# Routing both expert passes in quarters from raw rows, the second inside the recurrence

### Which function is being tuned?

```python
def ffn(x):                                   # x: 4096 x 128
    probs = softmax(x @ Wr + br)              # 8 experts, the best one is taken
    gate, idx = max(probs), argmax(probs)
    mask = one_hot(idx, 8)
    pos = cumsum(mask, axis=0) * mask         # rank among the tokens of the same expert, from 1
    mask = mask * (pos < 512)                 # tokens past the capacity are dropped
    # rows are multiplied by the gate on the way in and on the way out
    expert_in[e, pos] = gate * x
    eo = relu(expert_in @ W1 + b1) @ W2 + b2
    return gate * eo[idx, pos]                # 0 for dropped tokens

x = hidden                                    # 2 x 2048 x 128
x = x + 0.5 * ffn(layernorm(x))
x = x + attention(layernorm(x))               # projections, conv, chunkwise delta rule, EMA, RMS norm, Wo
x = x + 0.5 * ffn(layernorm(x))
```

### What was edited?

Both passes now route in four quarters of 8 tiles. The router's matrix is centred once, so logits come from raw rows (first pass) or from the attention's input and output (second pass: a start from the turned rows, and eight more columns of the output projection). The scale and the offset of the layer norm, multiplied by the gate, travel with the raw row as two more columns, and VectorE applies them when the expert's rows are loaded. Ranks come from one matmul with a triangle on the quarter's one-hots and one with the running counts. A quarter's eight scatters start when its indices are written. In the second pass a routing step stands at fixed places of iterations 8 to 23 of VectorE's recurrence, which is written out instead of looped (16 to 23 are its tail); a quarter holds four tiles of either sequence, the first sequence's places run downwards and the second's upwards from the middle of 1024 rows per expert, and a window of 512 rows is chosen at the end from the first sequence's counts. The second pass has blank rows of its own, written at the start.

```diff
...
-    DI = D + 1
+    DI = D + 3
     SL = CAP // P
-    slots_d = nc.dram_tensor("expert_rows", [2 * N, DI], F32).ap()
+    NQ = 4
+    TQ = NT // NQ
+    BIG = 9728
+    slots_d = [nc.dram_tensor(f"expert_rows{k}", [BIG + N, DI], F32).ap() for k in range(2)]
     back_d = nc.dram_tensor("token_rows", [2 * N, D], F32).ap()
-    slots_v = slots_d[0:N, :].rearrange("(e p s) d -> e p (s d)", p=P, s=SL)
-    slot_ids = slots_d[0:N, :].rearrange("(e p s) d -> p e s d", p=P, s=SL)[:, :, :, D:DI]
     gate_d = nc.dram_tensor("gate_rows", [SG, 5 * H, 2 * 512], F32).ap()
...
+        def tiles_of(k, Q):
+
+            return [8 * Q + n for n in range(TQ)] if k == 0 else [l * NO + 4 * Q + j for l in range(B) for j in range(TQ // B)]
+        place_of = [{t1: Q * TQ + n for Q in range(NQ) for n, t1 in enumerate(tiles_of(k, Q))} for k in range(2)]
...
+            def fill_rows(k, row, e, done):
+
+                sp.dma_start(slots_d[k][row:row + CAP, :].rearrange("(p s) d -> p (s d)", s=SL), blank[e]).then_inc(done, 16)
             sp.wait_ge(zero_ready, 1)
             sp.wait_ge(sem("spare_ready"), 1)
             for e in range(E):
...
             for e in range(E):
-                sp.dma_start(back_v[:, SL * e:SL * e + SL, :], W[10][:, 0:SL * D].rearrange("p (s d) -> p s d", s=SL)).then_inc(sem("back_zeroed"), 16)
+                sp.dma_start(back_v[:, SL * e:SL * e + SL, :], W[10][:, SL * DI:SL * DI + D].unsqueeze(1).to_broadcast([P, SL, D])).then_inc(sem("back_zeroed"), 16)
             with nc.allow_non_contiguous_dma(reason="small"):
                 for n, (w, c) in enumerate(wsrc):
...
                     sp.dma_start(onw[CH * h:CH * h + CH, :], t["L0_attn_onorm_w"].rearrange("(d a) -> d a", a=1)).then_inc(w_in, 16)
+            for e in range(E):
+                for h in range(2):
+                    fill_rows(1, 2 * CAP * e + CAP * h, e, sem("zeroed_second"))
...
                         sp.wait_ge(s["returned"][e % 4], 16 * SL * (k * E // 4 + e // 4))
-                    sp.dma_start(XE[e % 4].rearrange("p s d -> p (s d)"), slots_v[e]).then_inc(s["rows_in"][e % 4], 16)
+                    first = windows[e] if k else CAP * e
+                    sp.dma_start(XE[e % 4].rearrange("p s d -> p (s d)"),
+                                 slots_d[k][ds(first, CAP), :].rearrange("(p s) d -> p (s d)", s=SL)).then_inc(s["rows_in"][e % 4], 16)
                 if k:
...
+                    sp.wait_ge(sem("first_kept"), 2 * NO)
+                    sp.wait_ge(sem("second_kept"), NO)
                 for e in range(4):
                     load_w1(e)
+                if k:
+                    sp.wait_ge(sem("windows_ready"), 1)
+                    windows = [sp.value_load(woff[0:1, e:e + 1], min_val=2 * CAP * e, max_val=2 * CAP * e + CAP) for e in range(E)]
                 sp.wait_ge(s["scattered"], 16 * NT)
...
                 s = ffn_sems(k)
-                if k == 0:
-                    pool.wait_ge(zeroed, 16 * E)
-                else:
-                    pool.wait_ge(sem("ids_reset"), 16 * E)
-                one(g.iota(token_ids, pattern=[[P, NT], [0, 1]], base=0, channel_multiplier=1))
-                for n in range(NT):
-                    pool.wait_ge(s["rows_ready"], n + 1)
-                    g.indirect_dma_start(slots_d, bass.IndirectOffsetOnAxis(ap=sidx[:, n:n + 1], axis=0),
-                                         XG[:, n, :], None).then_inc(s["scattered"], 16)
+                pool.wait_ge(zeroed if k == 0 else sem("zeroed_second"), 16 * E * (k + 1))
+                for Q in range(NQ):
+                    pool.wait_ge(s["rows_ready"], Q + 1)
+                    for n, t1 in enumerate(tiles_of(k, Q)):
+                        g.indirect_dma_start(slots_d[k], bass.IndirectOffsetOnAxis(ap=sidx[:, Q * TQ + n:Q * TQ + n + 1], axis=0),
+                                             X[:, t1, :], None).then_inc(s["scattered"], 16)
...
-            ffn_consts(1)
-
-
-            pool.wait_ge(sem("first_kept"), 2 * NO)
+            pool.wait_ge(sem("gram_banks"), 4 * SG)
+            pool.wait_ge(sem("sqq_ready"), SG)
+            pool.wait_ge(sem("k_chunked"), SG)
+            routing_consts(1)
+
...
+            def ranks(k, count, Q, out):
+
+                s = ffn_sems(k)
+                pe.wait_ge(s["onehot_ready"], count)
+                mm(out, early, oh, start=True, stop=False, skip_group_check=True)
+                mm(out, onesb, inc[Q % 2], start=False, stop=True, skip_group_check=True).then_inc(s["ranks_done"], 1)
+
+            def route_first():
+
+                centre_router()
+                turn_tokens(0)
+                for g in range(NG):
+                    if g + 1 < NG:
+                        turn_tokens(g + 1)
+                    logits(g)
+                    if g >= 3 and g % 2:
+                        if g == 3:
+                            pe.wait_ge(consts, 1)
+                        ranks(0, g // 2, g // 2 - 1, ps[g // 2 - 1][:, 0:TQ * E])
+                ranks(0, NQ, NQ - 1, ps[NQ - 1][:, 0:TQ * E])
+                pe.wait_ge(sem("ranks_taken"), NQ)
+                turn_weights()
+                pe.wait_ge(w_taken, NWT)
+
             def ffn(k):
                 s = ffn_sems(k)
-                pe.wait_ge(fw_in, 16 * 5 * (k + 1))
...
+                pe.wait_ge(fw_in, 16 * 3 * (k + 1))
 
                 def turn_rows(e):
-                    pe.wait_ge(s["rows_in"][e % 4], (k * E // 4 + e // 4) * 16 + 16)
+                    pe.wait_ge(s["rows_scaled"], (e + 1) * SL)
...
+            def start_logits():
+
+                pe.wait_ge(sem("proj_taken"), NP * SG)
+                for t1 in range(NT):
+                    b, c = t1 // NO, t1 % NO * P + KT - 1
+                    o = place_of[1][t1] * E
+                    last = mm(ps[0][:, o:o + E], XNT[:, b, c:c + P], wrc[:, :], start=True, stop=True)
+                last.then_inc(sem("lgx_done"), 1)
+            start_logits()
             join_first(SG - 1)
...
+            def proj_out(o, r, ranked=None):
                 pe.wait_ge(sem("on_ready"), o + 4)
                 pe.wait_ge(sem("attn_added"), o + 4)
+                if ranked is not None:
+                    ranks(1, ranked, 0, ps[5][:, B * PE_:B * PE_ + TQ * E])
                 for b in range(B):
-                    last = mm(ps[5][:, P * b:P * b + P], on[r][:, P * b:P * b + P], wo[:, :], start=True, stop=True)
+                    last = mm(ps[5][:, PE_ * b:PE_ * b + PE_], on[r][:, P * b:P * b + P], wo[:, :], start=True, stop=True)
                 last.then_inc(sem("wo_done"), 1)
...
+                    proj_out(i - 3, 1 - r)
 
             def hold_clock(n):
 
...
-                iteration(j * 2, 0)
-                iteration(j * 2 + 1, 1)
+                iteration(j * 2, 0, j)
+                iteration(j * 2 + 1, 1, j)
             norms(NO - 2, 0)
             proj_out(NO - 3, 1)
             norms(NO - 1, 1)
             proj_out(NO - 2, 0)
+            pe.wait_ge(sem("uw_taken"), NO + 1)
+            ranks(1, NO // 2 + 1, 2, ps[0][:, 0:TQ * E])
             proj_out(NO - 1, 1)
+            last_counts = inc[(NQ - 1) % 2].rearrange("p (g j) -> p g j", j=TQ // B)[:, :, TQ // B - 1]
+            pe.wait_ge(ffn_sems(1)["onehot_ready"], NO // 2 + 2)
+            mm(ps[1][:, TQ * E:TQ * E + E * B], onesb, last_counts, start=True, stop=True, skip_group_check=True)
+            ranks(1, NO // 2 + 2, NQ - 1, ps[1][:, 0:TQ * E])
...
+            def spread(k, Q):
+
+                s = ffn_sems(k)
+                act.wait_ge(s["var_ready"], Q + 1)
+                q = slice(Q * TQ, Q * TQ + TQ)
+                a(rstd[:, q], var[:, q], ACT.Abs_reciprocal_sqrt, bias=ceps[:, 0:1]).then_inc(s["y_ready"], 1)
+
+            def exponents(k, Q):
+
+                s = ffn_sems(k)
+                act.wait_ge(s["z_ready"], Q + 1)
+                a(ex, z, ACT.Exp).then_inc(s["exp_ready"], 1)
...
+            def moments(k, Q):
+
+                q = slice(Q * TQ, Q * TQ + TQ)
+                did(v.tensor_tensor(diff, st[:, q, 1], st[:, q, 4], ALU.subtract))
+                did(v.tensor_tensor(var[:, q], st[:, q, 2], st[:, q, 5], ALU.add))
+                did(v.tensor_tensor(mean[:, q], st[:, q, 1], st[:, q, 4], ALU.add))
+                dve_steps.wait(2)
+                did(v.scalar_tensor_tensor(out=diff, in0=diff, scalar=0.25, in1=diff, op0=ALU.mult, op1=ALU.mult))
+                dve_steps.wait()
+                v.scalar_tensor_tensor(out=var[:, q], in0=var[:, q], scalar=1.0 / D, in1=diff, op0=ALU.mult,
+                                       op1=ALU.add).then_inc(ffn_sems(k)["var_ready"], 1)
+
+            def refine(k, Q):
+
+                q = slice(Q * TQ, Q * TQ + TQ)
+                dve.wait_ge(ffn_sems(k)["y_ready"], Q + 1)
+                did(v.scalar_tensor_tensor(out=newton, in0=var[:, q], scalar=EPS_LN, in1=rstd[:, q], op0=ALU.add, op1=ALU.mult))
+                dve_steps.wait()
```

(299 more changed lines are left out.)

377 lines of the change are left out of this document (125 added, 252 removed).

### What did one profiled run look like?

One profiled execution on the slowest core, in us unless ns is written; L12 is line 12 of the kernel. 1 busy time (PEld: TensorE's weight loads), 2 busy tenths in 40 slices (PEclk: granted clock), 3 DMA queues, 4 the chain that ended last, 5 costly groups with the idle time before them and its releaser, 6 DMA issues. The chain is left out here.

```text
span 604.0 us, 19386 instructions
## 1 busy us (share of the span) xinstructions
PE 357.8 (59%) x8130; PEld 250.8 (42%) x8130; DVE 301.3 (50%) x957; ACT 165.6 (27%) x295; POOL 180.2 (30%) x213
## 2 busy tenths in 40 slices
PE   0762036603978967976986048899998670027600
PEld 0751024401434444445445045787887570015300
DVE  6697001109656746645844921477777586001105
ACT  1221012301792332242242012455453220002300
POOL 4037726760012132114114040000000017736760
PEclk9999998855998977976976559999999555558855
DMA  9911132314003023013014032000000001132319
GB/s 221 285 37 49 53 96 78 103 56 126 1 7 108 0 61 94 1 42 112 1 29 123 0 91 22 3 1 0 0 0 2 17 9 54 53 96 68 112 48 278
DMA packets 46853, 38.28 MB, mean 63 GB/s; under 512 B 13084, under 2 KB 38192, under 8 KB 46800
## 3 DMA queue, kind: packets, MB, share of 16 engines
q1 hardware_dynamic: 42704, 29.09, 17.8%
q0 software_dynamic: 4096, 8.43, 4.2%
HBM read 22.42 MB, written 15.07 MB: 62 GB/s over the span
## 5 line engine op out<-in xcount | busy, mean ns | idle before, releaser
L608 PE MATMUL bank<-XNT,cw 128*128 (+1 forms) x192 | 86.5, 607 | 3.2 <-issue 2.5
L437 POOL DMA_INDIRECT expert_rows<-XG,VKA x64 | 62.0, 969 | 80.2 <-DVE XG L1153 65.3
L444 POOL DMA_INDIRECT token_rows<-W x64 | 61.3, 957 | 43.2 <-DVE W L1180 24.6
L569 PE MATMUL bank<-ident,W 128*128 128x128 f32 x64 | 12.5, 327 | 78.0 <-DMA W<-expert_rows 78.0
L608 PEld LDWEIGHTS bank<-XNT,cw 128*128 128x128 f32 x192 | 36.7, 194 | 48.8 <-issue 47.7
L530 PE MATMUL bank<-ident,VKA 128*128 128x128 f32 x96 | 23.1, 391 | 52.1 <-DVE VKA L1211 24.4
L569 PEld LDWEIGHTS bank<-ident,W 128*128 128x128 f32 x64 | 8.7, 163 | 92.2 <-DMA W<-expert_rows 63.4
L530 PEld LDWEIGHTS bank<-ident,VKA 128*128 128x128 f32 x96 | 17.5, 214 | 57.0 <-DVE VKA L1211 26.6
L630 PE MATMUL bank<-KQ 32*32 32x64 f32 x1024 | 27.1, 288 | 15.7 <-DVE VKA L1278 14.2
L1180 DVE TENSOR_TENSOR W<-bank,XNT 128x512 f32<-128x512 f32 x8 | 5.5, 692 | 59.7 <-PE bank L582 59.7
L1180 DVE TENSOR_TENSOR W<-bank,VKA 128x512 f32<-128x512 f32 x8 | 5.5, 691 | 57.3 <-PE bank L582 57.3
(11 more groups left out here) (207 smaller groups left out, 810.3 us busy)
## 6 DMA issues: line engine op xcount, KB each, us to landing
W<-expert_rows SPq DMA_DIRECT2D x16, 258.0 KB, 2.7
XG<-token_rows SPq DMA_DIRECT2D x16, 256.0 KB, 4.9
W<-gate_rows SPq DMA_DIRECT2D x32, 128.0 KB, 2.8
MX<-gate_rows SPq DMA_DIRECT2D x64, 64.0 KB, 2.1
expert_rows<-XG SPq DMA_DIRECT2D x8, 258.0 KB, 7.2
X<-in_L_attn_hidden_states SPq DMA_DIRECT2D x4, 512.0 KB, 5.9
token_rows<-W SPq DMA_DIRECT2D x8, 256.0 KB, 5.9
out_x<-X SPq DMA_DIRECT2D x8, 256.0 KB, 3.4
```

The source lines that it names most:

```text
L437: g.indirect_dma_start(slots_d, bass.IndirectOffsetOnAxis(ap=sidx[:, n:n + 1], axis=0), XG[:, n, :], None).then_inc(s["scattered"], 16)
L444: g.indirect_dma_start(back_d, bass.IndirectOffsetOnAxis(ap=XE[e % 4][:, c, D:DI].bitcast(U32), axis=0), EO[e % 4][:, c, :], None).then_in ...
L569: last = tr(ps[e % 2][:, P * c:P * c + P], XE[e % 4][:, c, 0:D], ident[:, :])
L608: last = mm(ps[n % 4][:, :], cw[:, kind * KT + j, :], XNT[:, b, ds(s * 512 + j, 512)], start=j == 0, stop=j == KT - 1)
```

### How long did it take before?

| what | value |
|---|---|
| median of 3 runs | 607.98 us (607.09 to 611.27) |
| profiled execution: its own time, its span | 605.81 us, 604.0 us |
| busy share of the span: TensorE, VectorE, ScalarE, GpSimd | 59%, 50%, 27%, 30% |
| HBM read and written | 22.42 MB, 15.07 MB |
| scatters to expert rows and to token rows, GpSimd | 64 each, 62.0 and 61.3 us busy |
| VectorE busy from 330 to 470 us, and from 470 to 536 us | 87.75 and 30.26 us |

### What was expected?

GpSimd's scatter, with routing ahead of it, was taken to bound the kernel in the second FFN pass. Terms -44 - 15 + 19 = -40 us gave 568 us, 8 times in 10 between 554 and 584 us.

### Did it help?

The kernel now needs 5.2% less time.

The changed kernel takes 576.56 us (574.72 to 578.25, median of 4 runs) against 607.54 us: a ratio of 0.948, 95% interval 0.9436 to 0.9525, that is 31 us less. It is faster, by 9 us less than the 40 us of the prediction's sum. The profiled execution took 574.72 us, its span is 573.0 us.

A forecast was written before the change was run, and what follows sets the result against it.

The forecast's parts named there:

- the 40 us of the prediction's sum: Whole kernel: gains of 44 and 15 us less 19 us of costs, -40 us in sum.
- Second pass, forecast 44 us less: Second FFN pass behind the attention: 22.4 us left of 66.5 us, as three quarters are routed earlier; 44 us less.
- First pass, forecast 15 us less: First FFN pass: one quarter routed at about 24 us, GpSimd then stays fed; 15 us less.
- The scaling of the rows by the expert: Both FFN passes: the expert scales its first four row blocks before turning them; 1 us a pass, +2 us.
- 6 us for routing steps: Recurrence: about 1.8 us in each of eight iterations, within VectorE's slack on average, ahead of the state's update at places; +6 us.
- 3 for the matmuls of the ranks: The ranks' matmuls: +3 us.
- 5 in the tail: Attention's tail: the third quarter's steps share it; +5 us.
- VectorE's waits for TensorE: Within the recurrence: 16.8 + 18.6 us, 2.2 us in each of 16 iterations, slack for routing steps.
- 3 us for new constants: Ahead of the recurrence: new constants on GpSimd; +3 us.
- The sum of -44, -15 and +19: Whole kernel: second pass -44 us, first pass -15 us, all costs +19 us; -40 us.
- The other side that was named: Whole kernel: 29 us of steps lengthen the state chain, waits as much again, scatters 15 us late; 622 us, slower 0.03.
- The 4.3 MB of further blank rows: First scatters, in the case for a slower kernel: extra blank rows delay them by 15 us.

### Why was the prediction right in direction and its gain 9 us too high?

**The main cause.** The kernel became faster because the work behind the attention became shorter. From the start of the attention's last residual to the landing of the last scatter to expert rows it took 67.6 us before and 21.6 us after: 46 us less. The first pass added 16.7 us. Two things share the 46 us. With the routing steps moved behind the recurrence, so that all 32 scatters stand behind the last residual again, the same stretch took 42.4 us: 25 us less than before, as quarters of raw rows let the first scatter start 0.8 us after the residual's start instead of 26.0 us (the tail ahead of the residual took 4.8 us longer than before). The other 21 us are the 16 scatters, 1.26 us each, that start while the attention still runs. Their routing steps made the way to the last residual 8.5 us longer; the kernel took 586.05 us without this overlap and 569.78 us with it, on the same chip.

**Second pass, forecast 44 us less: right in size, not in composition.** The forecast had 10 us of routing for the last quarter, eight scatters and the landing behind the attention, 22.4 us in sum. The last quarter's routing took 7.0 us (from the end of the statistics at 482.98 us to its indices at 489.96 us), but none of it is on the chain: the third quarter's indices were written only at 481.99 us, its eight scatters covered the fourth quarter's routing, and the chain is sixteen scatters. Both readings come to nearly the same, which is luck: 20.7 us were left from the end of the statistics to the landing.

**First pass, forecast 15 us less: right.** The first scatter moved from 39.43 to 21.95 us, 17.5 us, and GpSimd stayed fed, one scatter every 1.28 us. The scaling of the rows by the expert, forecast at 1 us a pass, accounts for at most the 0.8 us here that were lost on the way (17.5 us were won at the first scatter, 16.7 at the first result) and 1.3 us in the second pass.

**Recurrence and tail, forecast 6 us for routing steps, 3 for the matmuls of the ranks and 5 in the tail, 14 us more: right in sum, in part by luck.** The tail grew by 5.1 us and the 16 iterations by 8.2 us, 13.3 in sum. But only the eight iterations from 8 to 15 carry routing, and these took 50.1 us instead of 43.9, 6.2 us more where 9 were forecast. The way through iterations 0 and 1, where nothing is routed, took 3.1 us more; the kernel before, with 26 idle instructions put into TensorE's program, took 2.8 us more there, so the place of TensorE's code (below) can make most of it. The forecast also let part of the steps vanish in VectorE's waits for TensorE, 35.4 us or 2.2 us for each iteration. One wait of 9.2 us among them lies ahead of the first iteration, so only 26.2 us, 1.6 for each, were there; 22.9 us stayed, and VectorE was busy 14.2 us longer in a stretch 13.3 us longer. The preparations between the spans and the recurrence, forecast at 3 us for new constants, took 3.3 us; 1.7 us of it is seen as VectorE's wait for GpSimd's last constant, and where the rest went was not shown.

**The step that failed: the stretch between counted as unchanged.** The sum of -44, -15 and +19 carried the first pass's gain whole through the spans of projection and solution to the end. It was not: 16.7 us ahead of them, 3.0 us behind. TensorE's code there is the same, but it lies 26 instructions further on. Where its loop over the spans jumps back, the trace of the changed kernel shows two loads of code, from 222.25 and from 225.25 us, against one before the change, from 234.91 us; between them one weight load gets through, then the engine idles for 2.68 us, and then the rest comes. The gaps at the two jumps are 4.92 and 4.42 us instead of 1.30 and 1.18, and the projections behind them take 22.3 us instead of 20.9; the granted clock stood at 0.50 behind the first gap, 1.00 before the change.

That the place of the code does this was shown by moving it. 26 idle instructions in the kernel before the change, which put its loop at the place that it has after it, made that kernel 12.9 us slower (620.04 against 607.14 us), 8.9 us of them in this stretch. So the place alone accounts for about 9 of the 13.7 us. 32 idle instructions ahead of the loop in the changed kernel took the gaps away and made it 13.4 us faster (556.43 against 569.78 us on the same chip). This is more than undoing a loss, as the shifted loop also stopped loading code: nine blocks in the round between the jumps in the changed kernel and in the kernel before it, none in the shifted one.

Measured, the steps of the trace are -16.7 + 13.7 + 3.3 + 13.3 - 46.0 + 1.3 = -31.1 us; the second term stood in no line of the forecast. The code came in loads of 16 KB, and 128 matmuls with their 128 weight loads stand between two stalls at the loop's exit (353.12 and 357.13 us). Why a jump back waits for a load at one place of the code and for none at another was not shown.

2.0 of the 13.7 us are of another kind: a VectorE instruction of 0.18 us took 2.20 us as it met a GpSimd operation that had begun 0.21 us before it (below). That instruction was long in one of the four spans in this profile, and in none in the profiles of the other five runs. The two rounds that contain the jumps hold 10.9 us in all, this one included; of the other 2.8 us, 1.3 lie ahead of the loop, where the granted clock was 0.79 against 0.77 before, and 1.5 behind its second jump, where it was 0.80 against 0.83; their cause was not shown.

**The other side that was named.** The forecast's way to a slower kernel needed late first scatters and routing steps that lengthen the recurrence by twice their 29 us. The 4.3 MB of further blank rows did not delay the first scatters, which started at 21.95 us, and the recurrence and its tail grew by 13.3 us in all.

**What stays open.** Why the same changed kernel took 576.56 us on one occasion and 569.78 us on another. The two profiled executions differ by 2.9 us only; the stalls at the jumps, 4.92 and 4.42 us in one, 3.69 and 3.97 us in the other, make 1.7 us, and the VectorE instruction of 2.20 us fell into the first alone. How much each of the routing steps costs the state's chain was not taken apart. And the kernel before the change was never moved to a place where its loop loads no code, so how much it would have gained there is not known.

### What carries over to other kernels?

Work that ends on a slow queue (here 1.26 us a scatter) is worth splitting so that the queue starts while the stage ahead still runs; the price in that stage, 8.5 us here, is to be set against the scatters taken off the end, 16 x 1.26 us. When an engine's code ahead of a loop changes in length, look at the gaps that the trace marks as issue where the loop jumps back, and at the number of instruction loads on the page, in both traces: code that is not touched cost 13 us more or less here by its place alone, and idle instructions ahead of it, put where the engine waits anyway (19.7 us here), are a cheap way to try another place.

### What did the runs show of the hardware that was not expected?

- A loop of 824 matmuls a round with as many weight loads ran without any stall for code from its second round on, jump included, once its start was moved by 32 instructions. At the place before, it broke off four times in the round from 227.73 to 281.04 us, for 2.16, 2.71, 0.58 and 4.42 us, with nine loads of 16 KB. On the queue that carries TensorE's code the loads fell from 40 to 22 with the shift, and in the shifted loop's second and third round there is none. Why nothing is loaded again at the one place and nine blocks at the other was not shown. Two stalls at the loop's exit in the changed kernel, 128 matmuls and their weight loads apart, with loads of code from 350.57 and 354.88 us:

```profile
353.12 1.90 PE L730 MATMUL bank<-W 32*32 32x16 f32 x128 [1.95 <-issue]
357.13 0.30 PE L730 MATMUL bank<-W 32*32 32x16 f32 x7 [2.11 <-issue]
```

- Some VectorE instructions were held until a GpSimd operation was over. In the changed kernel one on 128 x 32 elements, 0.18 us elsewhere, lasted until the GpSimd operation begun just ahead of it had ended:

```profile
213.79 2.38 POOL L539 TENSOR_TENSOR W<-W 128x1024 f32<-128x1024 f32 x1 [3.67 <-DMA W<-gate_rows]
214.00 2.20 DVE L1433 TENSOR_SCALAR small<-small 128x32 f32<-128x32 f32 x1
```

  The same pair missed each other in the kernel before: VectorE's began at 228.70 us and took 0.18 us, GpSimd's began at 228.94 us. The two of the changed kernel end within 0.03 us of each other, at 216.20 and 216.17 us. The same shows elsewhere: another TENSOR_SCALAR of VectorE on 128 x 32 elements (line 1417 of the changed kernel) takes 0.18 us in the first span and 1.13 to 1.14 us in the three others. In the second span it ran from 200.53 to 201.66 us, beside a GpSimd operation from 199.28 to 201.63 us. Not every instruction was held: the 16 that read a bank at line 1451 took 0.415 to 0.426 us each, also the two from 216.92 us on, while GpSimd's operation from 216.51 to 218.42 us ran.
